# First attention of a two-block kernel: head stacks turned by transposing DMAs, a residual add moved to GpSimd, second rows kept on chip, half of a zero fill moved one stage later

### Which function is being tuned?

```python
x = x + xattn0(layernorm(x), ctx, ctx)      # 32 blocks of 128 rows x 256, 16 heads of 16
x = x + ffn0(layernorm(x), Wr, rb, W1..W3, Ws1..Ws3)   # 8 experts, top 2, and a shared expert
x = x + xattn1(layernorm(x), ctx, ...)
x = x + ffn1(layernorm(x), ...)             # butterfly layers

def xattn0(q, k, v):                        # per block b and head h, depth 16
    weights = softmax(einsum('bqhd,bkhd->bhqk', q / 4, k))
    return einsum('bhqk,bkhd->bqhd', weights, v)
def ffn0(x, ...):
    logits = x @ Wr / 16                    # top 2 of 8 by logits + rb, softmax over the two
    out    = sum over the chosen experts e of w_e * (x@W1[e] * silu(x@W3[e])) @ W2[e]
    return out + (x@Ws1 * silu(x@Ws3)) @ Ws2
```

### What does the change do?

What it does, in the order of the data:

- x and ctx are loaded two tiles per DMA (`pairs`), ctx six deep instead of four.
- PE's 16 turning matmuls and ACT's four copies per tile go. SP issues two transposing DMAs per tile instead, `ks` to `kT` and `qs` to `qT` (`turn`), which become three deep.
- The residual add goes from DVE to POOL (`residual`), first in POOL's loop body; DVE takes the second statistics one tile later (`second_stats`), between the first maxima and the norm.
- POOL's two reciprocal deviations per tile (of tile t-1's second norm and of tile t+4's first) become one add and one power on two columns (`deviations`).
- The rest of the second rows is formed in PSUM: PE subtracts the high half by one matmul with a scaled negative identity (`negh`), ACT scales and casts (`second_low`). DVE's `second_rest` goes. The logits are copied by ACT. Second rows and router run one tile later.
- `h1` stays on chip: tiles 0 to 23 in the six last slices of `wm`, 24 to 31 in `h1_last`. `h1_d`, its stores and its loads `ht` go. The scatters read `h1_at`; ACT waits for them before it converts a weight into one of the six slices.
- 16 of the 36 zero fills stay in the attention, every second tile; 20 are issued at t = 0 of the shared expert. A partition's two rows become contiguous in DRAM.
- The three conversions of `wsm` are spread over the last three tiles.

The diff, cut to its core:

```diff
@@ SP, first attention
+                    def turn(t):
+                        if 0 <= t < NB:
+                            sp.wait_ge(s_ks, 2 * t + 2)
+                            if t >= 3:
+                                sp.wait_ge(s_st1, 2 * t - 4)
+                            sp.dma_start_transpose(kT[:, t % 3, :, :], ks[:, t % 2, :, :, :].rearrange("p h l d -> p (h l d)")
+                                                   ).then_inc(s_kT[t % 2], 16)
+                            sp.wait_ge(s_ql, t + 1)
+                            sp.dma_start_transpose(qT[:, t % 3, :, :], qs[:, t % 2, :, :, :].rearrange("p h l d -> p (h l d)")
+                                                   ).then_inc(s_qT[t % 2], 16)
...
+                    for t in range(-2, NB + 3):
+                        turn(t + 2)
+                        if t >= 0 and t % 2 == 0:
+                            load(t + 6)
+                        store_x1(t - 1)
+                        if t % 2 == 1:
+                            fill(t // 2)
+                        store_h1T(t - 3)
@@ POOL, first attention
-                        rstd(t - 1, s_mv2, s_rs2, mv2, rs2)
-                        keys(t + 3)
-                            query_rest(t + 3)
-                            rstd(t + 4, s_mv1, s_rs1, mv1, rs1)
+                    for t in range(1 - LEAD, NB + 1):
+                        residual(t - 1)
+                        keys_high(t + 3)
+                        deviations(t - 1)
+                        keys_low(t + 3)
+                        value_stack(t + 3)
+                        query_rest(t + 3)
@@ DVE, first attention
-                        router(t - 2)
                         maxima(t + 1, 0)
-                        second_norm(t - 1)
+                        second_stats(t - 1)
                         normed(t + 3)
                         maxima(t + 1, 1)
-                        second_rest(t - 1)
-                        input_stats(t + 5)
+                        second_norm(t - 1)
+                        input_stats(t + LEAD)
+                        shared_weights(t - (NB - 3))
                         attended(t)
@@ ACT, first attention
                         exponents(t, 1)
-                        queries(t + 2, 0)
+                        router(t - 3)
                         shift(t + 1, 0)
                         turned_values(t)
-                        second_rows(t - 1)
-                        queries(t + 2, 1)
+                        second_high(t - 2)
                         exponents(t + 1, 0)
                         shift(t + 1, 1)
+                        second_low(t - 2)
                         query_high(t + 3)
-                        keys(t + 2, 0)
-                        keys(t + 2, 1)
@@ PE, first attention
-                        queries(t + 2, 0)
-                        queries(t + 2, 1)
-                        keys(t + 2, 0)
-                        keys(t + 2, 1)
+                        second_rest(t - 2)
@@ shared expert: SP, ACT, POOL
+                        if t == 0:
+                            for i in range(FILLED, NT // 2):
+                                sp.dma_start(xs_d[2 * P * i:2 * P * (i + 1), :].rearrange("(p a) d -> p a d", a=2),
+                                             zeros[:, :, :]).then_inc(s_zero, 16)
-                            sp.dma_start(ht[:, a, :, :], pairs(h1_d, t + 3)).then_inc(s_ht[a], 16)
+                            if n >= KEPT:
+                                act.wait_ge(s_scat[n - KEPT], 128)
-                        pool.wait_ge(s_ht[t % 4], 16 * (t // 4 + 1))
+                        if t % 2 == 0 and t >= 4:
+                            pool.wait_ge(s_scat[t // 2 - 2], 128)
```

More of the change, by code:

```diff
@@ L201, in fill @@
-                    def fill(t):
-                        if t == 0:
-                            sp.wait_ge(s_c, CONSTS)
-                            for i, w in enumerate((Ws3, Ws1, Ws2)):
-                                sp.dma_start(stage[:, i, :].rearrange("p (c n) -> p c n", n=w.shape[1]),
-                                             w.rearrange("(c p) n -> p c n", p=P)).then_inc(s_ws, 16)
-                        sp.dma_start(xs_d[2 * P * t:2 * P * (t + 1), :].rearrange("(a p) d -> p a d", p=P),
-                                     zeros[:, :, :]).then_inc(s_zero, 16)
@@ new lines, in shared_weights @@
+                    def shared_weights():
+                        for i, w in enumerate((Ws3, Ws1, Ws2)):
+                            sp.dma_start(stage[:, i, :].rearrange("p (c n) -> p c n", n=w.shape[1]),
+                                         w.rearrange("(c p) n -> p c n", p=P)).then_inc(s_ws, 16)
+                    def fill(t):
+                        if 0 <= t < FILLED:
+                            sp.dma_start(xs_d[2 * P * t:2 * P * (t + 1), :].rearrange("(p a) d -> p a d", a=2),
+                                         zeros[:, :, :]).then_inc(s_zero, 16)
@@ new lines, in store_x1, with store_h1T @@
+                    def store_x1(t):
+                        if 0 <= t < NB:
+                            sp.wait_ge(s_x1, t + 1)
+                            sp.dma_start(x1_d[t, :, :], x1[:, t % 2, :]).then_inc(s_x1st[t % 2], 16)
+                    def store_h1T(t):
+                        if 0 <= t < NB:
+                            sp.wait_ge(s_h1l, t + 1)
+                            sp.dma_start(h1T_d[t, :, :], hr[:, t % 2, :, :, :]).then_inc(s_h1Tst[t % 2], 16)
+                    for t in range(0, 6, 2):
+                        load(t)
+                        if t == 0:
+                            sp.dma_start(wr[:, :, :], Wr.rearrange("(c p) e -> p c e", p=P)).then_inc(s_wr, 16)
@@ L269, in _, with residual @@
                     one = ones[:, 0:1].unsqueeze(1).broadcast_to([P, NH, DH])
                     one2 = ones[:, 0:1].unsqueeze(1).unsqueeze(1).broadcast_to([P, NH, 2, DH])
-                    def keys(t):
+                    def residual(t):
                         if 0 <= t < NB:
-                            pool.wait_ge(s_lx[t % NX], 32 * (t // NX + 1))
-                            pool.wait_ge(s_xn, t + 1)
+                            pool.wait_ge(s_nm, t + 1)
+                            G.tensor_tensor(out=x1[:, t % 2, :], in0=x1[:, t % 2, :], in1=xb[:, t % NX, :],
+                                            op=ALU.add).then_inc(s_x1, 1)
@@ L281, in keys, with keys_low @@
-                            if t == 0:
-                                query_rest(0)
+                                            in1=one2, op=ALU.mult).then_inc(s_ks, 1)
+                    def keys_low(t):
+                        if 0 <= t < NB:
+                            pool.wait_ge(s_ks, 2 * t + 1)
+                            G.tensor_tensor(out=ks[:, t % 2, :, 1, :], in0=heads(cb[:, t % NC, :]),
+                                            in1=ks[:, t % 2, :, 0, :], op=ALU.subtract).then_inc(s_ks, 1)
@@ L396, in selector, with shared_weights @@
                         V.tensor_copy(selb[:, :, :], self_[:, :, :]).then_inc(s_kf, 1)
+                    def shared_weights(i):
+                        if 0 <= i < 3:
+                            dve.wait_ge(s_wsh, i + 1)
+                            V.scalar_tensor_tensor(wsm[:, i, LO, :], stage[:, i, :], WS, wsm[:, i, HI, :],
+                                                   ALU.mult, ALU.subtract)
                     input_stats(0)
@@ L401, in _ @@
                     dve.wait_ge(s_c, CONSTS)
-                    for t in range(-4, NB + 2):
-                        router(t - 2)
+                    for t in range(1 - LEAD, NB + 1):
                         if t == -1:
@@ L475, in _ @@
                     act.wait_ge(s_c, CONSTS)
-                    for t in range(-4, NB + 1):
+                    for t in range(-3, NB + 3):
                         if t == -2:
@@ L701, in _ @@
                         if t == NP - 1:
-                            for k in range(4):
-                                sp.wait_ge(s_scat[k], 64 * (NP // 4))
+                            for k in range(7):
+                                sp.wait_ge(s_scat[k], 128 if k < 6 else 64 * (NP - 12))
                             for i in range(2):
```

298 lines of the change are left out of this document (120 added, 178 removed).

### What does the profiler show before the change?

How to read it: one execution, slowest core, us unless ns; L and a number is a source line. 1 busy time by engine, 2 the same in 40 slices (tenths; PEclk the granted TensorE clock), 3 DMA queues, 4 the chain that set the end, 5 groups by cost and what they waited for, 6 DMA issues and landing times. The chain is left out here.

```text
span 1070.0 us, 27041 instructions
## 1 busy us (share of the span) xinstructions
PE 977.7 (91%) x9282; PEld 757.6 (71%) x9282; DVE 708.4 (66%) x1682; ACT 558.5 (52%) x1140; POOL 558.9 (52%) x737
## 2 busy tenths in 40 slices
PE   5999999767699989999999999877999998999998
PEld 3666666556388856666666666546989997989897
DVE  6999999756366734445455555457888975565653
ACT  5999999723154523333323333335445546667664
POOL 6777777204544549999999990227556501000000
PEclk9999999979699999999999999988999999999999
DMA  5455444346599874555445555724454302211110
GB/s 147 156 163 161 151 155 141 100 153 197 180 296 318 284 212 155 187 174 177 139 93 121 122 117 118 177 79 129 127 155 142 120 31 70 61 41 60 39 50 30
DMA packets 153161, 147.90 MB, mean 138 GB/s; under 512 B 51440, under 2 KB 141776, under 8 KB 151248
## 3 DMA queue, kind: packets, MB, share of 16 engines
q1 hardware_dynamic: 143808, 111.60, 35.8%
q0 software_dynamic: 9232, 34.67, 9.8%
HBM read 84.22 MB, written 52.30 MB: 128 GB/s over the span
## 5 line engine op out<-in xcount | busy, mean ns | idle before, releaser
L941 POOL DMA_INDIRECT xs_d<-ht,slot x64 | 67.0, 1048 | 86.5 <-DMA ht<-h_d 40.3
L1082 PE MATMUL Ye<-wm,hT 128*128 x852 | 105.9, 274 | 2.7 <-DMA hT<-hs 2.5
L1082 PE MATMUL Ge<-wm,xT 128*128 x426 | 104.3, 381 | 2.1 <-issue 1.0
L1082 PE MATMUL Ue<-wm,xT 128*128 x426 | 103.5, 379 | 0.0
L1082 PEld LDWEIGHTS Ye<-wm,hT 128*128 128x128 f16 x852 | 83.6, 98 | 27.3 <-issue 3.5
L1943 ACT ACTIVATE gf<-H,bup,wdesc 128x256 f32<-128x256 f32 x128 | 71.8, 563 | 54.1 <-DVE g L1916 33.9
L1972 PE MATMUL H<-T6s,wm 128*128 128x256 f16 x768 | 94.0, 273 | 2.7 <-PEq L1381 1.6
L1984 PE MATMUL Y<-wm,g 128*128 128x256 f16 x768 | 93.8, 273 | 1.5 <-DVE g L1916 1.5
L1414 POOL DMA_INDIRECT yg<-ys_d,slot x64 | 66.8, 1044 | 51.8 <-DMA ys_d<-ye 34.4
L1916 DVE SCALAR_TENSOR_TENSOR g<-gf,g 128x512 f16<-128x512 f32 x64 | 44.7, 698 | 71.0 <-ACT g L1948 71.0
L1150 ACT ACTIVATE sg<-Ge 128x512 f32<-128x512 f32 x71 | 42.4, 597 | 82.8 <-PE Ge L1082 82.8
(11 more groups left out here) (291 smaller groups left out, 2497.2 us busy)
## 6 DMA issues: line engine op xcount, KB each, us to landing
stage<-in_L_ffn_W_dram SPq DMA_DIRECT2D x24, 512.0 KB
xs_d<-zeros SPq DMA_DIRECT2D x36, 256.0 KB, 2.6
ys_d<-ye SPq DMA_DIRECT2D x71, 128.0 KB, 2.1
xe<-xs_d SPq DMA_DIRECT2D x69, 128.0 KB, 2.4
bw<-in_L_ffn_up_weights_dram POOLq DMA_DIRECT2D x7, 1024.0 KB, 5.7
bw<-_L_ffn_down_weights_dram POOLq DMA_DIRECT2D x7, 1024.0 KB, 5.6
xb<-in_x_dram SPq DMA_DIRECT2D x32, 128.0 KB, 2.4
cb<-in_ctx_dram SPq DMA_DIRECT2D x32, 128.0 KB, 3.1
```

Of the source, the lines that this page charges most:

```text
L941: nc.gpsimd.indirect_dma_start(out=xs_d[:, :], out_offset=bass.IndirectOffsetOnAxis(ap=slot[:, j, 2 * t + i:2 * t + i + 1], axis=0), in_=h ...
L1082: last = nc.tensor.matmul(bank, left[:, xp, c, :], wm[:, kind, bass.ds(e, 1), wp, c * width:(c + 1) * width], start=i == 0 and c == 0, sto ...
```

### How long did it take before?

| | |
|---|---|
| Time, median of 3 runs | 1049.26 us (1045.29 to 1050.29) |
| Span of the profiled execution | 1070.0 us; no other time of it is listed |
| PE busy in the span | 977.7 us, 91% |
| DVE, ACT, POOL busy | 708.4 us (66%), 558.5 us (52%), 558.9 us (52%) |
| DMA moved | 147.90 MB, 138 GB/s in the mean |

### Did it help?

Run time went down by 1.4%.

The changed kernel takes 1034.79 us (median of 4 runs, 1030.64 to 1039.32) against 1048.1 us of the kernel before in the same comparison: a ratio of 0.9861, 95% interval 0.9833 to 0.9888, some 13 to 14 us faster. The prediction was 1020 (1009 to 1038): the sign and the range held, but less than half of the predicted 29.3 us came. The forecast's period, 5.2 to 5.5 us per tile, was missed on the slow side. Time and mean period are those of the rival "transposing DMAs queue", which had 1034 in its middle, but not its pattern: the late landings are those of a few tiles.

The account below looks back on a forecast made before the run. DVE was taken to bound the first attention at 6.07 us per tile. Gain = 202.02 - 12.75 + 4.3 - 31 T, 29.3 us at T = 5.30; 1049.3 - 29.3 = 1020 us, range 1009 to 1038.

Parts of the forecast that it names:

- The forecast's period: First attention: time per tile after the change, 5.30 us taken, 5.2 to 5.5 as the forecast case, chance 0.50.
- transposing DMAs queue: Rival, first attention: landings of 4.65 to 5.8 us make the period 5.5 to 6.08; 1026 to 1044 us, chance 0.19.
- DVE bounds the kernel before; 0.97 us per tile leave it: First attention: DVE runs without a stop at 6.07 us per tile; work moved off it leaves 5.10.
- The residual ring: Attention tile: second maxima, query copy, `query_rest`, residual on POOL, second statistics, norm, second maxima again; summed to 5.31 us.
- A transposing DMA costs 1.4 us of the queue: SP's DMA queue, attention: 1.4 us each, two per tile; with other transfers 4.9 us per tile, 92% of 5.3.
- The slower rival: SP's queue bounds the attention: 2.2 us per transposing DMA, 6.45 us per tile, a loss of 6, 1056 us, chance 0.08.
- Landings hide below 4.25; 3.9 taken, 4.9 at most: Attention, transposing DMAs' issue-to-landing time in us: at 3.9 the two-tile ring needs 5.1 per tile; it bounds from 4.25.
- the 2.05 us of other traffic per tile: SP's queue, attention: x, ctx, x1, hr and half a zero fill, 640 KB per tile, costing 2.05 us.
- 31 T: Gain sum: 31 tile periods T between the first and last block's first maxima in the attention, T = 5.30 us.
- First maxima at 12.75: Attention's start: first block's first maxima at 12.75 us, 0.5 later than before.
- ends 4.3: Attention's end: 2.4 us from the last tile's earlier `attended`, 1.9 from fills no longer holding the barrier, together 4.3 gained.
- shared expert 0: Shared expert: PE still ends the stage, so nothing taken; bounds 4 us gained and 5 lost.

Follow-up runs that it names:

- e8: Changed kernel with the shared-weight, `hq` and `xq` reads spread or moved to later tiles, and PE's router behind the next first scores: 1030.16 us, ratio 0.9822 to the kernel before.
- e9: Changed kernel with five rows of eight transfers (transposing DMAs, loads, fills, alone or paired) put ahead of its tile loop: 1098.37 us, one run.
- e3: Changed kernel with each tile's two transposing DMAs made plain copies of the same bytes, heads not turned: 1023.94 us, ratio 0.9775 to the kernel before.
- e1: Changed kernel with no zero fills in the first attention, all 36 in the shared expert: 1039.43 us, ratio 0.9903 to the kernel before.
- e5: Changed kernel with x and ctx loads from tile 6 on issued by ACT through its own DMA queue: 1034.99 us, ratio 0.9861 to the kernel before.
- e7: Changed kernel with the shared-weight, `hq` and `xq` reads issued at the same places by ACT through its own queue: 1033.21 us, ratio 0.9857 to the kernel before.
- e12: e8 with no zero fills in the first attention and ctx loaded at odd tiles, apart from x: 1030.85 us, ratio 0.9817 to the kernel before.
- e13: Changed kernel with three rows of sixteen on-chip transfers ahead of its tile loop: transposing with engines waiting, transposing beside tiny instructions, plain copies beside them: 1102.01 us, one run.
- e14: e8 with no zero fills in the first attention and the query made earlier within its tile: 1028.08 us, ratio 0.9807 to the kernel before.
- e4: Changed kernel with the residual add back on DVE, behind the division, second statistics still one tile later: 1038.54 us, ratio 0.9904 to the kernel before.

### Why was the prediction right in sign and too good in size?

- *DVE bounds the kernel before; 0.97 us per tile leave it.* Right. With PE's order out of the way (e8) DVE runs its shortest tiles in 4.93; 5.10 was predicted.
- *The residual ring sets 5.31.* Right number, wrong ring: that it came within 0.04 is luck. DVE did not wait for the residual (727 ns, 683 predicted); the 0.38 us of idle time stands ahead of the first maxima, and e8 shows PE's order behind it.
- *A transposing DMA costs 1.4 us of the queue.* Held: 1.2 by itself in e9, and it adds to what goes beside it. The slower rival's 2.2 did not come, nor the 1.9 that I later read out of the queue's share.
- *Landings hide below 4.25; 3.9 taken, 4.9 at most.* **This is the step that failed.** The bound was about right, but landings reach 5.7 us, since the queue stands when an instruction packet falls into a transposing DMA, and since 1.5 MB of shared weights and 0.5 MB of `hq` and `xq` pass in one go, which the 2.05 us of other traffic per tile did not contain. In the sum it is the term 31 T, with T = 5.80 for 5.30: 15.4 us. By the table, 8.4 of it are the two large reads, 5.0 single late landings, and 2.2 ACT's conversions of the shared weights, which the prediction had left out of the tiles; 2.7 of the first two are the tiles at the lower clock behind PE's waits, which the prediction did not have either. The rows held the warning: in the earlier trace rows one issue took 2214 ns and one landing 4.2 us. They are the same DMA, issued at 576.9 us, and the only one of the 22 with two instruction packets beside it, in the half microseconds from 577.5 and 578.5. I read the issue as the sign of a full queue.
- *First maxima at 12.75, ends 4.3, shared expert 0.* 13.14, 4.6, and nothing that the timed runs show. Start (-0.4), ends (+0.3) and T (-15.4) make 13.8 of 29.3.

Shown: that the time goes when the waits for qT go and nothing else grows (e3), that in single tiles neither the other bytes in the queue nor the place in it make qT late (e1, e5, e7, e12), that the stall behind the shared weights is the loads' own (e3, and no instruction packet runs from 45 to 54.9 us in the changed kernel), and that instruction packets make a queue with transposing DMAs stand (e13). That the single late landings in the kernel come from these packets follows from e13 and from the eight packets and standstills side by side; no run of the kernel itself goes without them. That the late engine is the one that the packet held follows only from the rate that is left: 7 GB/s, where 16 engines move some 200 in e13's first row. Open: how much of the 3.0 us behind `hq` and `xq` is their bytes and how much the standstill at 78 us, and what a kernel with fewer instructions would gain; that was not tried.

### What carries over to other kernels?

Cost a DMA on a path by its latest landing, not by its median or its share of the queue, and ask how much slack there is between the last instruction that feeds it and the first that needs it: reordering three functions took the waits away here, where taking a quarter megabyte per two tiles out of the queue did not; the time went into longer DVE instructions instead, so ask also what a new order lays side by side. One-off transfers count where they fall: 2 of 156 MB stalled a stage by 8 us. A long wait of PE can cost twice, by itself and by the lower clock behind it. And when the bound moves off an engine, everything that it covered, such as ACT's three conversions, comes onto the path.

### What did the runs show of the hardware?

- A packet of the queues of kind "instruction" (13 of 0.21 MB together on q8 in 100 us, 16 KB each) lets a queue with transposing DMAs stand for 0.5 to 1.5 us, and plain copies hardly at all (e13). The Trainium skill, Runtime: NRT & Kernel Launch, section Instruction fetch mechanics, has engines fetch their instructions in blocks of 16 KiB by DMA and calls the cost mostly hidden; the size agrees with q8's rows, the cost does not where a transposing DMA is beside it.
- A queue's share can exceed 100% and says little of room: 206.1% in a stretch where 0.14 MB moved, 101.6% in e9's row of 4.20 MB.
- Some of DVE's elementwise instructions from on-chip memory to on-chip memory get longer, up to twice, when most of their time lies beside POOL's elementwise work: the norm 413 ns, 807 in e14; the residual add 425 before, 778 in e4. That is read from timelines; no run tests it alone. The statistics beside such work stay at 415 in e14, and the division out of PSUM at 424 in all. The Trainium skill, Advanced Engine Details and Errata, section VectorE Performance Modes, says that VectorE's second port is shared with GpSimd and that GpSimd's instructions and VectorE's two-port ones block each other. That the norm gets longer is in line with it, though no row shows in which mode it runs; the add, to which that section's table gives no two-port mode, is slowed all the same.
- TensorE's granted clock was 0.50, the lower of its two levels, in the tiles behind PE's waits of 4.2, 2.0 and 1.2 us (after the change), and eight matmuls of the scores took 0.61 us there instead of 0.40.
